# A recommendation kernel with pairwise dot products: three table look-ups done from a hi part and a lo part

## What was changed

Tables 2, 3 and 4 are each turned into two float32r operands: hi, a copy by ScalarE into a float32r tile, and lo, the difference of the table and hi, made by VectorE from a second copy of the table that ScalarE writes into PSUM. The one-hot tile is float32r, and each of these three tables is multiplied twice (hi, then lo) into the same accumulators. Tables 0 and 1 are multiplied in float32 as before. The look-ups stand in steps 0, 1, 3, 5 and 7, and dots begin in step 7. The ids are spread for two tables by one float32r matmul of 512 columns, followed by 8 filler transposes. The last unit is turned in two halves, so that one more quad stands between them and two quads follow the second. X holds 24 gathers and not 48; the one-row id tile lies in XT; the look-up accumulators share banks 0 and 1, and banks 2 and 3 hold the PSUM copies.

```diff
+SPLIT_FROM = 2
+PART_RING = 3
-X_RING = 48
+X_RING = 24
-WARM_FIRST, WARM_LAST = 28, 8
-LOOK_AT = {2 * n: (2 * n, 2 * n + 1) for n in range(N_LOOK)}
-DOTS_FROM = 2 * N_LOOK - 2
+WARM_FIRST, WARM_IDS, WARM_LAST = 28, 8, 8
+TABLE_AT = (0, 1, 3, 5, 7)
+LOOK_AT = {TABLE_AT[n]: (2 * n, 2 * n + 1) for n in range(N_LOOK)}
+DOTS_FROM = TABLE_AT[-1]
+SPLIT_AT = {TABLE_AT[n - 2]: (2 * n, 2 * n + 1) for n in range(SPLIT_FROM, N_LOOK)}
+HALF_QUADS = (UNIT * LAST_UNIT + P) // F // QUAD
...
-        onehot = [sb(f"onehot{k}", [P, CHUNK_TILES, ROWS]) for k in range(ONEHOT_RING)]
+        onehot = [sb(f"onehot{k}", [P, CHUNK_TILES, ROWS], F32R) for k in range(ONEHOT_RING)]
+        part_hi = [sb(f"part_hi{k}", [P, CHUNK_TILES, DEPTH], F32R) for k in range(PART_RING)]
+        part_lo = [sb(f"part_lo{k}", [P, CHUNK_TILES, DEPTH], F32R) for k in range(PART_RING)]
...
+            def turn_half(e):
+                if e == 0:
+                    wait_copied(LAST_UNIT - 1)
+                else:
+                    wait_copied(LAST_UNIT)
+                    pe.wait_ge(y_ready, 1)
+                g = 2 * LAST_UNIT + e
+                pe.wait_ge(gathered[g], 16)
+                for h in range(HALVES):
+                    last = pe.transpose(last_rows(e, h), X[:, g % X_RING, h * P:(h + 1) * P], ident[:, :])
+                last.then_inc(turned, 1)
...
             def look_up(q):
...
+                at = q - SPLIT_CHUNK
+                for part, ready, count in ((part_hi, hi_ready, at + 1), (part_lo, lo_ready, 2 * at + 2)):
+                    pe.wait_ge(ready, count)
+                    for h in range(HALVES):
+                        if c == 0 and part is part_hi:
+                            pe.wait_ge(looked_stored, HALVES * (n - 1) + h + 1)
+                        for r in range(CHUNK_TILES):
+                            last = pe.matmul(look_ps[n % 2][h], part[q % PART_RING][0:TABLE_P, r, h * P:(h + 1) * P],
+                                             onehot[q % ONEHOT_RING][0:TABLE_P, r, :],
+                                             start=(c == 0 and part is part_hi and r == 0),
+                                             stop=(c == 1 and part is part_lo and r == CHUNK_TILES - 1))
+                        if part is part_lo:
+                            last.then_inc(looked_up, 1)
...
+            def make_lo(q):
+                at = q - SPLIT_CHUNK
+                if at >= PART_RING:
+                    dve.wait_ge(looked_up, HALVES * (q - PART_RING + 1))
+                dve.wait_ge(hi_ready, at + 1)
+                for b in range(2):
+                    tiles = slice(PAIR_TILES * b, PAIR_TILES * (b + 1))
+                    dve.wait_ge(x_staged, 2 * at + b + 1)
+                    dve.tensor_tensor(part_lo[q % PART_RING][0:TABLE_P, tiles, :], x_ps[b][0:TABLE_P],
+                                      part_hi[q % PART_RING][0:TABLE_P, tiles, :].bitcast(F32),
+                                      ALU.subtract).then_inc(lo_ready, 1)
...
+            def make_hi(q):
+                at = q - SPLIT_CHUNK
+                act.wait_ge(table_landed[q // 2], 32)
+                if at >= PART_RING:
+                    act.wait_ge(looked_up, HALVES * (q - PART_RING + 1))
+                copy(part_hi[q % PART_RING][0:TABLE_P], chunk_of(q)).then_inc(hi_ready, 1)
+                for b in range(2):
+                    if at > 0:
+                        act.wait_ge(lo_ready, 2 * (at - 1) + b + 1)
+                    copy(x_ps[b][0:TABLE_P], chunk_of(q)[:, PAIR_TILES * b:PAIR_TILES * (b + 1), :]).then_inc(x_staged, 1)
...
-            turn_unit(LAST_UNIT)
-            wait_copied(UNITS)
-            dots(quads_until(UNITS - 1), QUADS)
+            pe.wait_ge(xt_by_dve, copied_by_dve(LAST_UNIT) + 1)
+            dots(quads_until(UNITS - 1), HALF_QUADS)
+            turn_half(1)
+            pe.wait_ge(xt_by_dve, copied_by_dve(LAST_UNIT) + 2)
+            pe.wait_ge(xt_by_act, copied_by_act(UNITS))
+            dots(HALF_QUADS, QUADS)
```

More of the change, by code:

```diff
@@ L43 @@
 LAST_UNIT = UNITS - 1
+SPLIT_FROM = 2
+SPLIT_CHUNK = 2 * SPLIT_FROM
+PART_RING = 3
 assert UNITS * UNIT == ROWS * F
-X_RING = 48
+X_RING = 24
 PACE = 320
@@ L103, in by_dve @@
     if u <= DOTS_FROM:
-        return u in (DOTS_FROM - 2, DOTS_FROM)
+        return u % 2 == 0
     if FIRST_DONE < u <= FIRST_DONE + 2:
@@ L118, in copied_by_act, with unit_spans @@
     return sum(not by_dve(v) for v in range(u))
-def unit_spans(u):
-    spans, at = [], 0
-    while at < UNIT:
+HALF_QUADS = (UNIT * LAST_UNIT + P) // F // QUAD
+def unit_spans(u, at=0, end=UNIT):
+    spans = []
+    while at < end:
         row, slot = divmod(UNIT * u + at, F)
-        left = UNIT - at
+        left = end - at
         if slot or left < F:
@@ L184, in build @@
         XT = sb("XT", [P, HALVES, ROWS, N_FEAT])
-        ids_row = sb("ids_row", [1, N_LOOK, ROWS], I32)
-        ids_f32 = sb("ids_f32", [1, N_LOOK, ROWS])
-        ones = sb("ones", [1, P])
+        ids_row = XT[0:1, 0, 0:N_LOOK * ROWS // N_FEAT, :].bitcast(I32).rearrange("p b f -> p (b f)").rearrange("p (n r) -> p n r", n=N_LOOK)
+        ids_f32 = sb("ids_f32", [1, N_LOOK, ROWS], F32R)
+        ones = sb("ones", [1, P], F32R)
+        ones_f32 = sb("ones_f32", [1, P])
         row_of = sb("row_of", [P, ROW_TILES])
@@ L215, in turned_rows, with last_rows @@
         def turned_rows(u, h):
-            return xt_ps[h][:, 0, :] if u == LAST_UNIT else xt_ps[u % 2][:, h, :]
+            return xt_ps[u % 2][:, h, :]
+        def last_rows(e, h):
+            if e == 0:
+                return xt_ps[LAST_UNIT % 2][:, h, 0:P]
+            return (xt_ps[1 - LAST_UNIT % 2][:, 0, 0:P], banks[0][:, 0, :])[h]
         banks = [ps(f"bank{k}", [P, 4, P]) for k in range(4)]
-        look_ps = [[banks[2 * k + h][:, 0:2, :].rearrange("p a b -> p (a b)") for h in range(HALVES)] for k in range(2)]
+        look_ps = [[banks[h][:, 2 * k:2 * k + 2, :].rearrange("p a b -> p (a b)") for h in range(HALVES)] for k in range(2)]
+        PAIR_TILES = CHUNK_TILES // 2
+        x_ps = [banks[2 + b][:, :, :].rearrange("p (r a) d -> p r (a d)", r=PAIR_TILES) for b in range(2)]
         turn_banks = [banks[0:3], [xt_ps[0][:, :, :].rearrange("p h (k b) -> p (h k) b", b=P),
@@ L232, in build @@
         ids_ps = [dots_ps[n // 2 % 2][:, 2 * (n % 2):2 * (n % 2) + 2, :].rearrange("p a b -> p (a b)") for n in range(N_LOOK)]
+        ID_PAIRS = (N_LOOK + 1) // 2
         ids_landed = sem("ids_landed")
@@ L249, in build @@
         looked_up = sem("looked_up")
+        hi_ready = sem("hi_ready")
+        x_staged = sem("x_staged")
+        lo_ready = sem("lo_ready")
         looked_stored = sem("looked_stored")
@@ L302, in _ @@
                       allow_small_or_imprecise_dtypes=True).then_inc(row_of_ready, 1)
-            pool.memset(ones[:, :], 1.0).then_inc(ones_ready, 1)
+            pool.memset(ones_f32[:, :], 1.0).then_inc(ones_ready, 1)
             pool.memset(ident[:, :], 0.0).then_inc(ident_zeroed, 1)
@@ L336, in turn_unit @@
                 if u >= 2:
-                    wait_copied(u if u == LAST_UNIT else u - 1)
+                    wait_copied(u - 1)
                 for e in range(2):
@@ L349, in keep_warm, with spread_ids @@
                     pe.transpose(banks[WARM_BANK][:, 0, :], ident[:, :], ident[:, :])
[L351 to L356, removed]
+            def spread_ids(pair):
+                if pair >= 2:
+                    pe.wait_ge(onehot_ready, 4 * (pair - 1))
+                tables_left = min(2, N_LOOK - 2 * pair)
+                pe.matmul(dots_ps[pair % 2][:, 0:2 * tables_left, :].rearrange("p a b -> p (a b)"), ones[:, :],
+                          ids_f32[:, 2 * pair:2 * pair + tables_left, :].rearrange("p n b -> p (n b)"),
+                          start=True, stop=True).then_inc(ids_spread, 1)
             def look_up(q):
@@ L363, in look_up @@
                 pe.wait_ge(onehot_ready, q + 1)
[L364 to L372, removed]
+                if n < SPLIT_FROM:
+                    for h in range(HALVES):
+                        if c == 0 and n > 0:
+                            pe.wait_ge(looked_stored, HALVES * (n - 1) + h + 1)
+                        for r in range(CHUNK_TILES):
+                            last = pe.matmul(look_ps[n % 2][h], chunk_of(q)[:, r, h * P:(h + 1) * P],
+                                             onehot[q % ONEHOT_RING][0:TABLE_P, r, :].bitcast(F32),
+                                             start=(c == 0 and r == 0), stop=(c == 1 and r == CHUNK_TILES - 1))
+                        last.then_inc(looked_up, 1)
+                    return
+                at = q - SPLIT_CHUNK
+                for part, ready, count in ((part_hi, hi_ready, at + 1), (part_lo, lo_ready, 2 * at + 2)):
+                    pe.wait_ge(ready, count)
+                    for h in range(HALVES):
+                        if c == 0 and part is part_hi:
```

(43 more changed lines are left out.)

## The program it belongs to

```python
e = jnp.stack([tbl_0[ids[:, 0]], ..., tbl_31[ids[:, 31]]], axis=1)   # [2048, 32, 256]
dots = jnp.einsum('bnd,bmd->bnm', e, e)
z = dots[:, iu, ju]                                  # the 496 pairs i < j
h = jnp.concatenate([z, dense_ctx], axis=1)          # [2048, 512]
h = jnp.maximum(h @ W_top1 + b_top1, 0.0)            # 512
h = jnp.maximum(h @ W_top2 + b_top2, 0.0)            # 256
y = h @ W_top3                                       # 1
```

## Where the time went without the edit

| | before |
|---|---|
| median of 3 runs | 110.02 us (109.94 to 111.18) |
| the profiled execution's own time | 110.03 us |
| its span (slowest core) | 108.3 us |
| TensorE busy | 101.5 us (94%) |
| GpSimd busy | 73.1 us (67%) |
| VectorE busy, ScalarE busy | 39.3 us, 36.9 us |
| look-up matmuls (L369) | 37.1 us busy |
| dots matmuls (L385) | 32.1 us busy |
| DMA engines busy | about 100% until 40 us, about 30% after |

### Profiler output for the unedited kernel

One profiled execution on the slowest core, in us unless ns is written; L12 is line 12 of the kernel. 1 busy time (PEld: TensorE's weight loads), 2 busy tenths in 40 slices (PEclk: granted clock), 3 DMA queues, 4 the chain that ended last, 5 costly groups with the idle time before them and its releaser, 6 DMA issues.

```text
span 108.3 us, 1811 instructions; the slowest of 8 cores (106.6 to 108.3 us)
## 1 busy us (share of the span) xinstructions
PE 101.5 (94%) x682; PEld 92.4 (85%) x682; DVE 39.3 (36%) x94; ACT 36.9 (34%) x108; POOL 73.1 (67%) x117
## 2 busy tenths in 40 slices
PE   3997999999899999999899999999999999977992
PEld 3985788887688988988799999998999899965990
DVE  0006913412404400300327452785512465339221
ACT  4400002602611502402254635476324255634111
POOL 4788778778778878878877877877877880000000
PEclk9999579999999999999999999999999999999999
DMA  1899999999999992322331332232232231000000
GB/s 25 175 272 275 213 233 257 204 247 219 244 217 337 389 281 83 101 79 68 97 89 56 100 101 59 88 97 68 85 98 65 80 97 48 6 0 0 0 0 0
DMA packets 4382, 13.96 MB, mean 129 GB/s; under 512 B 1763, under 2 KB 1764, under 8 KB 3621
## 3 DMA queue, kind: packets, MB, share of 16 engines
q1 hardware_dynamic: 1782, 6.78, 24.9%
q0 software_dynamic: 2592, 7.08, 23.7%
HBM read 13.85 MB, written 0.00 MB: 128 GB/s over the span
## 4 chain that ended last, share of the span: by engine, by line
PE 68%; DMA 15%; POOL 9%; issue 3%; ACT 2%; DVE 1%
PE dots_ps L385 27%; PE bank L369 19%; DMA X<-joined,rows_sb 13%; PE xt_ps L342 10%; PE bank L411 7%; POOL X L321 6%; PE bank L423 3%; POOL pace L319 3%; DMA ids_sb<-ids 2%; PE bank L431 1%; ACT Z L604 1%; PE bank L402 1%; PE xt_ps L402 0%; DVE XT L489 0%; DVE T L529 0%
## 5 line engine op out<-in xcount | busy, mean ns | idle before, releaser
L321 POOL DMA_INDIRECT X<-joined,rows_sb x54 | 51.7, 957 | 15.3 <-POOL pace L319 14.4
L369 PE MATMUL bank<-onehot,stage 125*128 125x256 f32 x160 | 37.1, 392 | 0.6 <-DVE onehot L513 0.6
L369 PEld LDWEIGHTS bank<-onehot,stage 125*128 125x128 f32 x160 | 31.2, 197 | 5.4 <-issue 1.0
L385 PE MATMUL dots_ps<-XT 128*128 128x128 f32 x256 | 32.1, 276 | 1.0 <-DVE XT L489 0.6
L385 PEld LDWEIGHTS dots_ps<-XT 128*128 128x128 f32 x256 | 30.1, 192 | 1.6 <-DVE XT L489 0.8
L513 DVE TENSOR_TENSOR onehot<-dots_ps,row_of 125x1024 f32<-125x1024 f32 x10 | 12.0, 1222 | 22.8 <-PE bank L369 16.4
L319 POOL MEMSET pace<- 128x320 f32 x53 | 20.1, 379 | 0.1
L604 ACT ACTIVATE XT<-bank 128x256 f32<-128x256 f32 x10 | 6.2, 618 | 36.8 <-PE bank L369 36.8
L498 DVE COPY Z<-dots_ps 32x128 f32<-32x128 f32 x32 | 11.9, 372 | 15.8 <-PE dots_ps L385 14.7
L604 ACT ACTIVATE Z<-dots_ps 32x128 f32<-32x128 f32 x32 | 12.4, 387 | 14.6 <-PE dots_ps L385 11.4
L342 PE MATMUL xt_ps<-ident,X 128*128 128x128 f32 x108 | 15.9, 274 | 0.4 <-DMA X<-joined,rows_sb 0.4
(11 more groups left out here) (35 smaller groups left out, 22.0 us busy)
## 6 DMA issues: line engine op xcount, KB each, us to landing
stage<-tbl SPq DMA_DIRECT2D x5, 896.0 KB
w_sb<-w SPq DMA_DIRECT2D x1, 1024.0 KB
X<-joined,rows_sb POOLq DMA_INDIRECT x54, 11.3
stage<-tbl SPq DMA_DIRECT2D x5, 104.0 KB
w_sb<-w SPq DMA_DIRECT2D x1, 512.0 KB
ids_sb<-ids SPq DMA_DIRECT2D x1, 54.0 KB, 1.8
ids_row<-ids_looked SPq DMA_DIRECT2D x1, 5.0 KB
dense_sb<-dense_ctx SPq DMA_DIRECT2D x1, 16.0 KB
```

The lines of the kernel that those rows point to most:

```text
L321: pool.indirect_dma_start(X[:, g % X_RING, :], None, joined, bass.IndirectOffsetOnAxis(rows_sb[:, g:g + 1], 0)).then_inc(gathered[g], 16)
L369: last = pe.matmul(look_ps[n % 2][h], chunk_of(q)[:, r, h * P:(h + 1) * P], onehot[q % ONEHOT_RING][0:TABLE_P, r, :], start=(c == 0 and r ...
L385: last = pe.matmul(dots_ps[g % 2][:, place, :], rows, rows, start=(h == 0), stop=(h == HALVES - 1))
```

## Forecast, written ahead of the run

TensorE was taken as the limit where the change acts, with the gathers then setting the end: dots end 3.5 to 4.5 us earlier, layers behind unchanged, so 110.0 less 4.0 gives 106.0 us, range 104.7 to 107.8 us.

## Timing with the edit

Faster: a run takes 3.0% less time than it did.

The changed kernel takes 106.88 us (median of 6 runs, 106.60 to 107.44); the kernel before, timed beside it, 110.09 us. The ratio is 0.970, 95% interval 0.966 to 0.974: 3.2 us faster. The profiled execution took 106.60 us with a span of 104.9 us, where before it was 110.03 us with 108.3 us. The spans of the eight cores are 104.0 to 104.9 us and were 106.6 to 108.3 us.

The account below looks back on a forecast made before the run.

Parts of the forecast that it names:

- The cap that it named: At the end of the dots: gathers set the end, the last landing at 91.2 to 92.2 us.
- the 11 us that the prediction saw TensorE save in the look-ups: Look-up tables on TensorE: 10 us from three split tables, perhaps 1 us more from fillers at the first table.
- the sentence on the order of the work: First look-up table, slow at 8.83 us: may gain 1 us more from the fillers.
- The price of the split matmul: Split tables: a float32r matmul takes a quarter of 0.43 us, so a table falls from 6.91 to 3.5 us.
- The cost of preparing hi and lo: ScalarE about 13 us, VectorE about 8 us more, where both mostly wait; their order may delay a unit some microseconds.
- The end: Last unit: TensorE would reach it near 86 us; dots end at 93.0 to 94.0 us and not 97.5.
- Three small terms: Behind the last gather, issued at 88.43 us: transposes 0.3 us, copy 0.5, two quads 0.9, issue 0.1.
- Turning the last unit in two halves: End of the dots: the halved last unit is worth about 1 us of the 4.0 us gain.
- The rival: Last steps: TensorE, waiting for gathers, falls to the lower clock, end layers at half speed, about 112 us; slower 0.06.
- The ring of 24: Gathers into X: 24 slots don't stop them, since units are turned long before their slot is wanted.

Follow-up runs that it names:

- the changed kernel with fast gathers: The changed kernel with the memset between two gathers at 240 columns and not 320; 123.69 us.

## Review

### Why the prediction was right

106.0 us was forecast (104.7 to 107.8) and 106.88 us measured. The cap that it named, the landing of the last gather, is there; its account of what fills the room under the cap was partly wrong.

**The main cause.** The kernel before was bound by TensorE, and the changed one is bound by its gathers (54 indirect DMAs, issued one by one by GpSimd with a small memset as pace between them), at 106.5 to 106.9 us. A longer memset put 0.04 us more between any two gathers, 2.1 us at the last one. That made the changed kernel 1.9 us slower (108.80 us) and the kernel before no slower (109.86 us). Giving TensorE a better start, by making the hi and lo parts after the copies of the turned units, brought 0.4 us (106.47 us), no more than the uncertainty, although TensorE then began its dots 1.4 to 3.3 us earlier on six of the eight cores. So 9.2 us of matmul time saved in the three tables and about 2 us saved at the start together show as 3.2 us: a part is lost in waits among the look-ups, the rest at the end.

**The parts of the gain.** Of the 11 us that the prediction saw TensorE save in the look-ups, it gave 10 to the split of three tables into hi and lo. The runs divide the gain otherwise: with everything but the split the kernel took 107.97 us against 109.99 us, and the kernel before with only the new order of look-ups (steps 0, 1, 3, 5, 7 and not 0, 2, 4, 6, 8, dots from step 7) and the 8 filler transposes behind the ids took 108.15 us against 110.43 us. So order and fillers alone give about 2 us of the 3.2, and the split adds 1.1 to 1.5 us to them (1.1 by the medians, 1.4% by the ratios 0.984 and 0.970). Under a cap such parts depend on the order in which they are added: the split without the new order and the fillers was not tried, and could have filled more of the same room. The step that failed is the sentence on the order of the work: fillers "may gain 1 us more", and the order of the look-ups had no term at all. Fillers alone gained nothing (110.44 us): in the profiled execution the second table then waited 0.5 to 2.3 us for the fourth gather, and on some cores the third waited as well. With the second table put behind one unit and not two, the gain gets through. The order alone was not tried, so how the 2 us divide between order and fillers is open.

**The price of the split matmul.** A float32r matmul was taken as a quarter of the 0.43 us of a float32 one, 0.108 us; 0.12 us was measured, so a table takes 3.85 us and not 3.5, and three save 9.2 us and not 10. The Trainium skill, in "FP8 and Floating Point Precision", TensorE Precision Notes, says that true FP32 takes 4 passes through the array. By that, this case's trace agrees roughly, with 0.43 us for a float32 matmul of 256 columns and 0.12 us for a float32r one, a ratio of 3.6.

**The cost of preparing hi and lo.** The prediction put ScalarE's and VectorE's extra work at about 13 and 8 us and said that their order "may hold up a unit for some microseconds". The sizes are right: on ScalarE hi and the PSUM copies took 12.9 us, on VectorE the lo parts 7.7 us. The hold-up is larger than it sounds. On VectorE the copy of a turned unit stood in the program behind a lo part, and the lo part waited for ScalarE. VectorE after, on the slowest core:

```profile
31.21 1.29 DVE L585 TENSOR_TENSOR part_lo<-bank,part_hi 125x512 fp32r<-125x512 f32 x2 [0.72 <-ACT bank L684]
32.42 0.81 DVE L543 COPY XT<-xt_ps 128x2 f32<-128x2 f32 x3
```

ScalarE had worked on that table's hi and PSUM copies from 27.55 to 31.60 us; for the next table it first waited 1.37 us for the table to land. TensorE is free from 31.0 us and gets the copy at 33.2. Such waits came to 2.6 to 4.6 us on the eight cores. On four of them the clock fell as well. TensorE after, on core 0, in stretches of 4 us (busy time of each engine, then the granted clock and the DMA share):

```profile
30.00:34.00 4.00, 1.58 (x14) 1.35 (x13) 3.28 (x8) 3.66 (x9) 3.27 (x6) 1.00 1.01 205
34.00:38.00 4.00, 4.00 (x22) 4.00 (x23) 3.39 (x4) 2.06 (x3) 3.37 (x5) 0.57 1.01 384
```

It was busy for 1.58 of 4 us, and the next 4 us ran at a mean clock of 0.57, most of it at the lower level: 8 float32r matmuls took 2.06 us there and 1.12 us elsewhere. So TensorE reached the dots at 44.3 to 47.8 us, only 1.4 to 4.2 us ahead of the kernel without the split, core by core, out of 9.2 us. At the end the gathers took part of what was left.

All executions together point to this stretch as the place where the clock falls. The mean granted clock of a core over an execution was below 0.99 in 41 of 48 cases in the changed kernel, in none of 32 without the split, and in 16 of 48 with hi and lo made after the copies, although that kernel waits longer for gathers at the end.

**The end.** TensorE was expected to be ready for the last unit near 86 us, well ahead of the gathers. It came to its last half at 92.06 us on the slowest core, after 2.6 us of waits for gathers, and at 91.8 us on core 5, which began its dots last (47.8 us), after only 0.5 us of them. Without these waits it would have been ready near 89.5 and 91.3 us (my estimate, the one less the other), so the margin was thinner than thought by 3 to 5 us. Forecast for the last dots were 93.0 to 94.0 us, and 94.1 us came. Three small terms were off. On the slowest core the ids landed 0.57 us later than on core 0 of before (2.40 against 1.83 us), so that all its gathers, which follow one another without slack, were 0.58 us later (89.01 against 88.43 us). The transposes of the last half started not when it landed, at 91.8 us, but 0.25 us later, since TensorE still had 12 records of dots to do. And the last two quads took 1.13 us and not 0.9. Turning the last unit in two halves was priced at about 1 us: between the two kernels without the split, one with the halves and the paired ids (107.97 us) and one without (108.15 us), there is 0.2 us, which is not more than the uncertainty. What it is worth under the gathers' limit was not tried.

**The rival.** A fall of the clock in the last steps, for 112 us, did not come: from 85 to 90 us TensorE was busy for 3.10 of 5 us on the slowest core, and the granted clock stayed at 1.00 there and through that core's last layers. The waits there were at most 1.1 us, with matmuls in between; on core 3 one was 1.84 us, and its clock stayed at 1.00 too. Only core 7 shows less than 1.00 behind 85 us, 0.95 from 95 to 105 us. The same mechanism did strike, but in the look-up stretch, after single waits of 2.4 to 3.4 us on four cores, while the other four had waits of 2.3 to 2.9 us there and kept the clock.

**The ring of 24.** X holds 24 gathers and not 48. As forecast, this stopped no gather: GpSimd's interval is 1.61 us from the second gather to the last.

### What to carry to other kernels

Before pricing work saved on the busiest engine, find the next limit and its date: here a sequence of 54 gathers of 1.61 us each, which no matmul can shorten, ended 3.6 us before TensorE came to the last of them, and that slack and not the 9.2 us saved was the size of the gain (3.2 us). Ask too what cheap changes of order would fill that same slack; here they alone gave 2 us. And when an engine is given preparatory work that waits for a load or for another engine, keep its short copies that others wait for ahead of it in its program.

### What the runs showed of the hardware

GpSimd's memset on 128 partitions took 0.31, 0.38 and 0.42 us for 240, 320 and 368 columns. With the shortest, gathers followed each other every 1.53 us and not 1.61, and in the profiled executions of the two kernels that had it cores 5 and 7 had spans of 114.4 to 122.0 us, the other six 100.6 to 103.8 us. All nine executions of the two took 121 to 130 us and not 107; in one, core 4 was behind as well (121.3 us). On core 5 GpSimd kept its pace from 60 us to its last gather but for one stop of about 0.9 us, while TensorE, VectorE and ScalarE showed long waits for each other (TensorE was busy for 13.9 of the 20 us from 40 to 60 us already). TensorE and GpSimd on core 5 of the changed kernel with fast gathers:

```profile
68.45 2.02 PE L441 MATMUL dots_ps<-XT 128*128 128x128 f32 x16 [2.21 <-ACT Z L684]
72.20 0.68 PE L441 MATMUL dots_ps<-XT 128*128 128x128 f32 x4 [1.72 <-DVE Z L558]
...
78.35 2.08 PE L441 MATMUL dots_ps<-XT 128*128 128x128 f32 x8 [3.25 <-DVE XT L543]
```

```profile
77.50 0.30 POOL L343 MEMSET pace<- 128x240 f32 x1 [0.94 <-remote]
```

Why only two or three cores, and what was held up, the traces do not tell. Nor is it the short memset alone: one of ten executions of the kernel before with the longest memset took 121.60 us, with cores 6 and 7 at 114.5 and 119.9 us and the others at 106.6 to 107.7 us. What the runs do show is that with 240 columns every execution had two or three cores far behind, so that in this kernel a memset of 240 columns did not lower the floor which the gathers set, although cores 0 to 3 did finish earlier. Lengths between 240 and 320 were not tried.
